# Placing the turning of a job's first quarter of x one round later in the state space stages

**Profile.** One profiled execution on the slowest core, in us unless ns is written; L12 is line 12 of the kernel. 1 busy time (PEld: TensorE's weight loads), 2 busy tenths in 40 slices (PEclk: granted clock), 3 DMA queues, 4 the chain that ended last, 5 costly groups with the idle time before them and its releaser, 6 DMA issues. The chain is left out here.

```text
span 2013.7 us, 30205 instructions
## 1 busy us (share of the span) xinstructions
PE 1721.7 (85%) x11138; PEld 1410.4 (70%) x11138; DVE 1468.0 (73%) x3097; ACT 1224.6 (61%) x2445; POOL 901.0 (45%) x872
## 2 busy tenths in 40 slices
PE   6899579988991767897889998898998999987899
PEld 4799357857991356775678885676776777766788
DVE  7888677579885766776777667677877877867665
ACT  3388347635870378228723435888888887887443
POOL 0577531006857300303622210376786777778411
PEclk9999779989995789788989998999999999999899
DMA  8588314016973100000020100000000000000111
GB/s 301 154 266 279 92 48 160 31 47 190 285 227 101 50 1 1 1 1 0 1 93 1 52 14 1 21 22 17 27 22 19 25 21 22 22 14 1 52 39 35
DMA packets 74320, 138.63 MB, mean 69 GB/s; under 512 B 11444, under 2 KB 52532, under 8 KB 73140
## 3 DMA queue, kind: packets, MB, share of 16 engines
q1 hardware_dynamic: 63412, 107.23, 16.3%
q0 software_dynamic: 10752, 29.37, 5.1%
HBM read 112.45 MB, written 24.12 MB: 68 GB/s over the span
## 5 line engine op out<-in xcount | busy, mean ns | idle before, releaser
L79 PE MATMUL ps<-work_r 128*128 128x256 f32 (+2 forms) x1392 | 288.9, 301 | 14.0 <-ACT work L87 5.4
L79 PE MATMUL ps<-H_r,wt_r 128*128 128x512 f32 (+1 forms) x732 | 290.1, 436 | 11.1 <-DVE wt_r L91 8.1
L79 PE MATMUL ps<-wt,work 128*128 128x256 f32 (+2 forms) x1144 | 238.5, 383 | 16.5 <-POOL work L91 6.9
L91 DVE TENSOR_TENSOR work<-work,ps 128x512 f32<-128x512 f32 (+4 forms) x314 | 177.7, 566 | 94.9 <-ACT work L87 58.7
L87 ACT ACTIVATE work<-ps 128x512 f32<-128x512 f32 (+3 forms) x355 | 168.2, 497 | 122.8 <-PE ps L79 100.1
L79 PEld LDWEIGHTS ps<-work_r 128*128 128x128 f32 (+1 forms) x1392 | 221.2, 187 | 25.1 <-ACT work L87 6.8
L79 PEld LDWEIGHTS ps<-wt,work 128*128 128x128 f32 (+1 forms) x1144 | 179.2, 208 | 43.9 <-ACT work L87 10.1
L99 DVE SCALAR_TENSOR_TENSOR wt<-ps,wt 128x511 f32<-128x511 f32 (+2 forms) x234 | 174.5, 748 | 35.3 <-ACT wt L87 29.6
L79 PE MATMUL ps<-ering_r,work_r 128*128 128x256 f32 (+1 forms) x806 | 193.4, 306 | 1.0 <-ACT work L87 1.0
L145 POOL DMA_INDIRECT work<-Hd,work x128 | 125.0, 977 | 153.2 <-DVE work L91 62.8
L91 POOL TENSOR_TENSOR work<-work 128x256 f32<-128x256 f32 (+2 forms) x164 | 139.5, 852 | 115.8 <-ACT work L87 87.9
(11 more groups left out here) (224 smaller groups left out, 4249.6 us busy)
## 6 DMA issues: line engine op xcount, KB each, us to landing
ering<-in_moe_w SPq DMA_DIRECT2D x85, 624.0 KB, 5.7
ye<-work SPq DMA_DIRECT2D x64, 256.0 KB, 4.7
wt<-in_ssd_wg SPq DMA_DIRECT2D x64, 128.0 KB, 2.2
ye<-early SPq DMA_DIRECT2D x1, 4096.0 KB, 14.6
wt<-in_ssd_wg SPq DMA_DIRECT2D x8, 512.0 KB, 3.6
Hd<-H SPq DMA_DIRECT2D x16, 128.0 KB, 1.7
wt<-in_ret_fc SPq DMA_DIRECT2D x2, 1024.0 KB, 12.1
work<-Hd,work POOLq DMA_INDIRECT x128, 4.4
```

The source lines that it names most:

```text
L79: self.last = self.e.matmul(o, l, r, start=start, stop=stop, skip_group_check=True)
L91: self.last = self.e.tensor_tensor(o, a, b, op)
```

**Old kernel.**

| what | value |
|---|---|
| median of three runs | 2009.92 us (2009.33 to 2011.92) |
| the profiled execution | 2015.64 us, its span 2013.7 us |
| PE busy | 1721.7 us, 85% |
| DVE busy | 1468.0 us, 73% |
| ACT busy | 1224.6 us, 61% |
| POOL busy | 901.0 us, 45% |
| PE's granted clock, mean | 0.915 of full speed |
| `ssd3`, from 1220 us to 1850 us | about 630 us |
| a period of a job in `ssd3` | 36.1 to 38.2 us |

**Reference program.**

```python
H, P, N, K, CHUNK = (64, 64, 128, 4, 32)                     # 64 heads of width 64, state of 128
proj = hidden_states @ in_proj_w                             # gate z, then x, B, C, then dt
hbc = silu(causal_conv1d(proj[..., D_INNER:D_INNER + CONV_DIM], conv_w) + conv_b)   # x, B, C
dt = jax.nn.softplus(dt + dt_bias); dA = dt * -jnp.exp(A_log)
cum = jnp.cumsum(dA, axis=2)                                 # within a chunk
decay = jnp.exp(jnp.where(mask, cum_i - cum_j, -jnp.inf))
scores = jnp.einsum('bcihn,bcjhn->bcijh', C_c, B_c) * decay * dt_j
Y_diag = jnp.einsum('bcijh,bcjhp->bcihp', scores, x_c)       # inside a chunk
states = jnp.einsum('bclh,bclhn,bclhp->bchpn', decay_states * dt_c, B_c, x_c)
prev_states = scan over chunks: new = chunk_decay * prev + states
Y_off = jnp.einsum('bclhn,bchpn,bclh->bclhp', C_c, prev_states, jnp.exp(cum))
hidden = (Y_diag + Y_off + D_param * x) * silu(z)
out = hidden * rsqrt(mean(hidden * hidden) + EPS) * norm_w @ out_proj_w
```

**Patch.** The turning of a unit that is the first quarter of its job gets a place of its own in the table, `("xt0", -2)`, behind `S`. It is executed one round later, but not at that round's end: ahead of it now stand, of that later round, `wo`, `E` and `S` on PE. The other three quarters keep their place at the end of the round. It is still the same step for every engine (`step = "xt"`); on ACT the copy that belongs to it comes ahead of `decay` as it did, since none of the steps between the two places has work for ACT in that round.

```diff
-        ROUND = (("add", 3), ("wo", 3), ("E", 0), ("gate", 2), ("state", 1), ("x", 0), ("scan", -5), ("keep", 0),
-                 ("S", 1), ("decay", 0), ("merge", 1), ("conv", -7), ("silu", -3), ("split", -8), ("scale", -1),
-                 ("sum", 2), ("square", 2), ("y", 1), ("z", -7), ("mask", 0), ("xd", 0), ("xt", -3))
+        ROUND = (("add", 3), ("wo", 3), ("E", 0), ("gate", 2), ("state", 1), ("x", 0), ("scan", -5), ("keep", 0), ("S", 1), ("xt0", -2), ("decay", 0), ("merge", 1), ("conv", -7), ("silu", -3), ("split", -8), ("scale", -1), ("sum", 2), ("square", 2), ("y", 1), ("z", -7), ("mask", 0), ("xd", 0), ("xt", -3))
...
                     if step in ("silu", "xd", "scan", "scale") and n % 4:
                         continue
+                    if step in ("xt", "xt0"):
+                        if (step == "xt0") != (n % 4 == 0):
+                            continue
+                        step = "xt"
                     j, c4 = n // 4, n % 4
                     todo.append(("unit", j, c4, step))
```

**Predicted.** PE was taken to bound the kernel, with its wait for ACT at the turning and the clock fall behind it; 20.3 + 8.5 + 0.7 + 0.2 = 29.7 us off 2009.92 gives 1980 us, range 1969 to 2000.

**After the run.** Faster: a run takes 1.5% less time than it did.

The changed kernel takes 1979.74 us (median of 8 runs, 1976.51 to 1983.07), the kernel before beside it 2010.92 us (8 runs). The ratio is 0.9845, 95% interval 0.9831 to 0.9860: 31 us faster. The forecast was 1980 us. The time is met. Not all of its steps are: the even periods are bound in another way than it gave, and `ssd2` gained more.

The account below looks back on a forecast made before the run.

Parts of the forecast that it names:

- The sum: Whole kernel: 20.3 (even periods) + 8.5 (odd) + 0.7 (last job) + 0.2 (`ssd2`) = 29.7 us less.
- The wait at the turning and its clock fall go: PE ahead of the turning: its 2.42 us wait for ACT goes, and the clock fall costing 1.67 us more.
- Odd periods, 8.5 us, paced by DVE: Seven odd periods of `ssd3` fall from 262.23 us to job 9's 36.25 each, no further, since DVE's work sets them.
- Even periods, 20.3 us: Seven even periods of `ssd3` fall from 257.92 to 237.6 us, 33.9 each.
- PE's own work 33.14 plus 0.8 us of waiting at `conv`: Even periods: PE's work at full clock plus its new wait at `conv` make the period of 33.9 us.
- Rival 2: ACT sets the pace of the even periods, which then give 7.9 us; sum 17.3, 1993 us; chance 13%.
- `wo` of the next round has 0.7 us to spare: Its bank, freed by ACT's exponent of the state's decay at 1482.9, is ready before PE comes at 1483.6.
- New wait at `conv`, 0.8 and 1.4 us: PE waits at `conv` for ACT's copy of z, 0.8 us in even and 1.4 in odd periods, 14 times.
- The clock stays up behind the shorter waits: Behind the remaining waits of 0.8 and 1.4 us PE's clock stays at 1.00, so nothing is charged.
- the rule that was weighed: Trainium skill: short idle times between product groups cycling through PSUM's banks make PE's clock go up and down all the time.
- The last job 0.7 us, `ssd2` 0.2 us: The ends: POOL's wait of 0.69 us goes in the last job, ACT's wait of 0.19 us in `ssd2`.
- Rival 5: Slower: whatever delays the moved turning delays ACT's copy and chain, up to 1 us per us in 15 periods; chance 7%.

Follow-up runs that it names:

- the fill experiment: Against the kernel before: two 128x512 products added ahead of the turning's wait in ssd3, so PE is not idle while ACT is in the SiLU; 1998.18 us, ratio 0.9916.

**Why the prediction was right or wrong.**

*The sum.* 29.7 us were forecast. The parts measured in the profiles add up to 33.7, and the medians lie 31.2 apart. That 1979.74 stands so close to 1980 is partly luck: the four parts gave 4 us more than was said, while stretches that the change does not touch took 1.0 us longer in the second profile and the median of the kernel before moved by 1.0 (2009.92, then 2010.92).

*The wait at the turning and its clock fall go.* Right. The entry of 35.8 us is gone, and the fill experiment splits the gain as the prediction did: 1.67 us of clock per period and, in the even ones, the wait on top.

*Odd periods, 8.5 us, paced by DVE.* Right: 9.6 us, a mean period of 36.1 where 36.25 was forecast. The wait for the split grew, as said, to 1.1 us on the mean, 1.4 at most from job 2 on. Finer than the prediction: what DVE there runs behind is ACT's first tap and not the split, as the moves of the SiLU of z and of the exponents showed.

*Even periods, 20.3 us.* The number is right, 20.8; the step that gave it, "PE's own work 33.14 plus 0.8 us of waiting at `conv`", is not. Taking that wait away left 33.97 at 33.97. What paces is ACT from the table load to the first tap, then DVE's convolution, then PE for 18.9 us, a loop that closes within 0.1 us of the forecast 33.9. The number was met by luck: PE's own work, 33.26 us of busy time in job 6, bounds the period from below as the forecast said, but the 0.7 us on top are the loop's. Rival 2 named ACT as the pace, and in that was nearer; its price (7.9 us, since ACT's exponents come only 1.1 us earlier) was wrong, as it took for granted that this loop had already paced the kernel before. There the turning and the clock did.

*`wo` of the next round has 0.7 us to spare.* It has 0.3: the exponent ends at 1468.80 + 0.57 = 1469.37 and `wo` begins at 1469.67:

```profile
1468.80 0.57 ACT L87 ACTIVATE work<-ps 128x512 f32<-128x512 f32 x1
...
1469.67 1.90 PE L79 MATMUL ps<-wt,work 128*128 128x256 f32 x8
```

And `scan`, four banks on, has nothing to spare: it waits 0.18 us. The prediction listed the new bank waits of `S` and `wo` and did not go on to `scan`, the one that ends last.

*New wait at `conv`, 0.8 and 1.4 us.* Sizes off: 0.52 and 1.13, in 13 periods where 14 were said, as in the last job no projection follows. The bank comes free when it was said (in job 6 `conv` starts 6.06 us behind the table load, 5.97 was worked out); PE comes there 0.37 us later than said.

*The clock stays up behind the shorter waits.* Right for the 13 waits at `conv`: 0.52 to 1.13 us, 1.00 in the windows. This goes against the rule that was weighed, the Trainium skill, TensorE: Matmul & The Clock Gate, "A second HAM failure mode: psum-queue depth-cycling"; no oscillation showed behind waits for a bank of this length. Not foreseen was job 1, where PE's wait for the split became 1.86 us with a fall behind it; its period is 36.28 against 36.14, so it cost 0.1.

*The last job 0.7 us, `ssd2` 0.2 us.* The first was 1.0. The second failed: 2.3 us. The prediction took ACT's wait of 0.19 us for all there was. ACT in the kernel before had one more directly behind it, 1.37 us for the next quarter's E. PE had stood 3.63 us ahead of the turning, and had a whole `E` and `S` still to do behind it, at the lower clock (0.50 from 953.42 to 957.50):

```profile
953.42 1.12 PE L83 MATMUL ps<-cst,wt 128*128 128x128 f32 x4 [3.63 <-ACT wt L87]
...
962.15 1.09 ACT L87 ACTIVATE ering<-ps 128x512 f32<-128x512 f32 x2 [1.37 <-PE ps L79]
```

Both are gone in the changed kernel, where the same ACT instruction starts at once:

```profile
960.73 1.08 ACT L87 ACTIVATE ering<-ps 128x512 f32<-128x512 f32 x2
...
956.54 2.00 PE L79 MATMUL ps<-wt,work 128*128 128x256 f32 x8 [0.43 <-ACT ering L87]
```

The last row is what `wo` waits for there: without `conv` and z in the ring its bank is one of E's, not one of the state's decay. How much of the 2.3 us is the wait and how much the clock, no run separates.

*Rival 5, slower by what holds up ACT's copy.* It did not come to pass, and its price is real: ACT held up at that copy for 0.97 us in an even period and 1.99 in an odd one cost the whole gain.

**What to carry to other kernels.**

When a wait of PE goes, follow the chain on through every engine until it comes back to its start: the period is that loop, and a new wait of PE beside it may cost nothing, as the 0.52 us at `conv` did. An instruction that releases another engine belongs ahead of those on its own engine that release nobody yet; here an order of ACT (tap first, then the exponents) was worth another 0.6%. A step that is moved on one engine must keep its place in the order of the engine that reads it, or move there too: the same turning one step further cost nothing when ACT's copy went along and 31 us when it did not.

**What the runs showed of the hardware.**

A wait of the same length may or may not bring PE's clock down. Behind 2.42 us of idle time at the turning PE fell to 1.2 GHz in every even period before and in two of seven in the kernel with the odd jobs moved; behind 1.86 us it fell once (0.55, job 1 of the changed kernel) and behind 1.98 us it did not (1.00, job 1 of the kernel with the odd jobs moved). One fall cost 1.67 us, 5.91 against 4.24 for the same products. What else decides, no run here shows.
